# Expert rows transposed by VectorE in 32x32 blocks, by way of DRAM, in place of TensorE transposes

### What does this kernel compute?

```python
x = x + tanh(g_xattn) * cross_attention(layernorm(x), ctx, Wq, Wkv)      # x: 16 x 256 x 512, one head of 512
xn = layernorm(x)
probs = softmax(xn @ gate_w + gate_b, axis=1)                            # over the 256 tokens
vals, idx = top_k(probs, 2)                                              # 2 of 8 experts for each token
h = relu(xn @ w1[e] + b1[e])                                             # each 512 -> 512
h = relu(h @ w2[e] + b2[e])
y = relu(h @ w3[e] + b3[e])
v[e] = sum over the tokens that chose e of vals * y                      # one row of 512 for each expert
out = x + tanh(g_ffn) * (indicator of the chosen experts @ v)
```

### Which lines change?

Tiles 0 to 3 are transposed by TensorE as before, but in the order in which piece `dc` takes the columns dc, dc+4, dc+8, ... of the rows. For tile 4 and on, `row_transposes` is gone from TensorE. SyncE stores the gathered rows to a DRAM buffer (`rows_dram`, two DMAs), and loads them back in four DMAs, one for each quarter of the 512 columns, each into 32 partitions, in pieces of 128 elements (512 bytes). VectorE transposes all 32x32 blocks in one instruction (`et`, in SBUF), and ScalarE and VectorE split `et` as a whole (one instruction each, where they had three for the three banks). Partition p of contraction chunk k then holds another row of w1's contraction than before, so w1 is loaded in that order, in four DMAs of 32 partitions each. The next gather waits for the store of the rows, not for the transposes. TensorE's wait for `et_los` ahead of layer 2 is left out in the loop, since the transposes no longer use the banks of layer 2.

```diff
--- before.py
+++ after.py
@@ -68,6 +68,11 @@
 AHEAD = 4
 
 
+QB = 32
+NQ = P // QB
+BY_BLOCKS = 4
+
+
 
 KNOWN = B - 4
 EARLY = 8
@@ -100,7 +105,10 @@
     xn2_v = xn2_dram.rearrange("(b p c) d -> b p c d", c=RC, p=P)
 
     slot_pair = nc.dram_tensor("slot_pair", (NSLOT, 2), U32).ap()
+
+    rows_dram = nc.dram_tensor("rows_dram", (TILE, D), F32).ap()
     w_dram = [w1, w2, w3]
+    W_IN = [16 * NQ, 16, 16]
     b_dram = [b1, b2, b3]
 
     with ExitStack() as ctx:
@@ -254,6 +262,8 @@
 
             h_hi1 = alloc(ph, "h_hi1", [P, DC, TILE], F32R)
             h_lo1 = alloc(ph, "h_lo1", [P, DC, TILE], F32R)
+            xq = alloc(ph, "xq", [P, TILE // QB, P], F32)
+            et = alloc(ph, "et", [P, DC, TILE], F32)
             h_hi, h_lo = [h_hi0, h_hi1], [h_lo0, h_lo1]
             w_hi, w_lo = [w_hi0, w_hi1, w_hi2], [w_lo0, w_lo1, w_lo2]
 
@@ -335,6 +345,7 @@
         w_his = [sem(f"w_his{n}") for n in range(3)]
         w_los = [sem(f"w_los{n}") for n in range(3)]
         idx_in, wb_in, gathered = sem("idx_in"), sem("wb_in"), sem("gathered")
+        rows_out, xq_in, et_ready = sem("rows_out"), sem("xq_in"), sem("et_ready")
         te_done, et_his, et_los = sem("te_done"), sem("et_his"), sem("et_los")
         l_done = [sem(f"l_done{n}") for n in range(3)]
         relu_done = [sem(f"relu_done{n}") for n in range(2)]
@@ -442,8 +453,14 @@
                 e = sp.value_load(table[0:1, bass.ds(m, 1), 0:1], min_val=0, max_val=E - 1)
 
                 def load():
-                    sp.dma_start(w_raw[n][:], w_dram[n][bass.ds(e, 1)].rearrange("a p c d -> (a p) c d")
-                                 ).then_inc(w_in[n], 16)
+                    if n > 0:
+                        sp.dma_start(w_raw[n][:], w_dram[n][bass.ds(e, 1)].rearrange("a p c d -> (a p) c d")
+                                     ).then_inc(w_in[n], 16)
+                    else:
+
+                        for q in range(NQ):
+                            rows = w_dram[0][bass.ds(e, 1), :, q].rearrange("a (i k) d -> i (a k) d", k=DC)
+                            sp.dma_start(w_raw[0][q * QB:(q + 1) * QB], rows).then_inc(w_in[0], 16)
 
                 if isinstance(m, int) and m == 0:
                     load()
@@ -453,7 +470,7 @@
                 with sp.If(e != previous):
                     load()
                 with sp.Else():
-                    sp.sem_inc(w_in[n], 16)
+                    sp.sem_inc(w_in[n], W_IN[n])
 
             def load_b(n, m):
                 if n < 2:
@@ -505,6 +522,24 @@
             load_w(0, 2)
             load_idx(3)
 
+            def store_rows(m):
+                need(sp, gathered, 16 * TH * (m + 1))
+                wait_alone(sp, "sp")
+                need(sp, xq_in, 16 * NQ * (m - BY_BLOCKS))
+                wait_alone(sp, "sp")
+                full = TILE // P
+                sp.dma_start(rows_dram[0:full * P].rearrange("(c p) d -> p c d", p=P), xg[:, 0:full]).then_inc(rows_out, 16)
+                sp.dma_start(rows_dram[full * P:], xg[0:TILE - full * P, full]).then_inc(rows_out, 16)
+
+            def load_quarters(m):
+                need(sp, rows_out, 32 * (m - BY_BLOCKS + 1))
+                wait_alone(sp, "sp")
+                need(sp, et_ready, m - BY_BLOCKS)
+                wait_alone(sp, "sp")
+                for q in range(NQ):
+                    rows = rows_dram[:, q * P:(q + 1) * P].rearrange("(g b) d -> b g d", b=QB)
+                    sp.dma_start(xq[q * QB:(q + 1) * QB], rows).then_inc(xq_in, 16)
+
             def tile(j, left):
                 if has_tile(1, left):
                     load_w(2, j + 1)
@@ -514,9 +549,13 @@
                     load_b(0, j + 2)
                 if has_tile(3, left):
                     load_w(0, j + 3)
+                    if not isinstance(j, int):
+                        store_rows(j + 3)
                 if has_tile(1, left):
                     load_b(2, j + 1)
                     load_wb(j + 1)
+                if has_tile(3, left) and not isinstance(j, int):
+                    load_quarters(j + 3)
                 if has_tile(4, left):
                     load_idx(j + 4)
 
@@ -525,6 +564,8 @@
             tiles = tiles_in_use(sp)
             for n in range(NSEND):
                 sp.wait_ge(pair_sent[n], 16 * RC * TOPK * sends_by_end(n))
+            store_rows(BY_BLOCKS)
+            load_quarters(BY_BLOCKS)
             tile_pipeline(sp, tile, tiles)
 
             for b in range(B):
@@ -612,7 +653,10 @@
                 need(pool, idx_in, 16 * TH * (m + 1))
                 if isinstance(m, int) and m == 0:
                     pool.wait_ge(xn2_ready, RC * KNOWN + 1)
-                need(pool, te_done, TH * m)
+                if isinstance(m, int) and m <= BY_BLOCKS:
+                    need(pool, te_done, TH * m)
+                else:
+                    need(pool, rows_out, 32 * (m - BY_BLOCKS))
                 wait_alone(pool, "pool")
 
                 rows = xn2_dram[0:KNOWN * S] if isinstance(m, int) and m < EARLY else xn2_dram
@@ -776,7 +820,7 @@
             pipeline(act, batch, *BATCHES)
 
             def split_w(n, m):
-                act.wait_ge(w_in[n], 16 * (m + 1))
+                act.wait_ge(w_in[n], W_IN[n] * (m + 1))
                 need(act, l_done[n], 2 * m)
                 act.activation(w_hi[n][:], w_raw[n][:], ACT.Copy).then_inc(w_his[n], 1)
 
@@ -799,6 +843,10 @@
 
             def et_high(m):
                 need(act, l_done[0], 2 * m)
+                if not isinstance(m, int):
+                    act.wait_ge(et_ready, m - BY_BLOCKS + 1)
+                    act.activation(et_hi[:], et[:], ACT.Copy).then_inc(et_his, TH)
+                    return
                 for c, (a, n) in enumerate(CHUNKS):
                     act.wait_ge(te_done, TH * m + c + 1)
                     act.activation(et_hi[:, :, a:a + n], row_banks(m)[c][:, 0:DC * n].rearrange("p (c s) -> p c s", c=DC),
@@ -1141,7 +1189,17 @@
                     dve.wait_ge(relu_done[n], DC * m + 2 * k + 2)
                     dve.tensor_copy(h_hi[n][:, 2 * k:2 * k + 2], h[:, 2 * k:2 * k + 2]).then_inc(h_his[n], 1)
 
+            def transpose_blocks(m):
+                dve.wait_ge(xq_in, 16 * NQ * (m - BY_BLOCKS + 1))
+                need(dve, et_his, TH * m)
+                dve.transpose(et[:].rearrange("p k (g b) -> p g k b", b=QB),
+                              xq[:].rearrange("p g (i k) -> p g k i", k=DC)).then_inc(et_ready, 1)
+
             def et_low(m):
+                if not isinstance(m, int):
+                    dve.wait_ge(et_his, TH * (m + 1))
+                    dve.tensor_tensor(et_lo[:], et[:], et_hi[:].bitcast(F32), ALU.subtract).then_inc(et_los, TH)
+                    return
                 for c, (a, n) in enumerate(CHUNKS):
                     dve.wait_ge(et_his, TH * m + c + 1)
                     low(et_lo[:, :, a:a + n], row_banks(m)[c][:, 0:DC * n].rearrange("p (c s) -> p c s", c=DC),
@@ -1218,6 +1276,8 @@
                     w_low(1, j + 1)
                     h_high(0, j + 1)
                 if has_tile(2, left):
+                    if not isinstance(j, int):
+                        transpose_blocks(j + 2)
                     w_low(0, j + 2)
                     et_low(j + 2)
                 if has_tile(0, left):
@@ -1440,7 +1500,8 @@
                     if k == 1:
                         need(pe, gt_los, 2 * B)
                 else:
-                    need(pe, et_los, TH * (m + (2 if has_tile(1, left) else 1)))
+                    if isinstance(m, int):
+                        need(pe, et_los, TH * (m + 2))
                     need(pe, relu_done[1], DC * m)
                 if isinstance(m, int) and m == 1:
                     need(pe, relu_done[0], 2 * DC)
@@ -1485,7 +1546,7 @@
                     else:
                         need(pe, relu_done[1], DC * (m - 2) + c + 1)
                     for dc in range(DC):
-                        last = pe.transpose(row_banks(m)[c][:, dc * n:(dc + 1) * n], xg[0:n, c, dc * P:(dc + 1) * P],
+                        last = pe.transpose(row_banks(m)[c][:, dc * n:(dc + 1) * n], xg[0:n, c, dc::DC],
                                             ident[0:n, 0:n])
                     last.then_inc(te_done, 1)
 
@@ -1526,7 +1587,7 @@
                 if has_tile(1, left):
                     layer1_half(j + 1, 0)
                     layer1_half(j + 1, 1)
-                if has_tile(2, left):
+                if has_tile(2, left) and isinstance(j, int):
                     row_transposes(j + 2)
                 if left == 1:
                     layer3_by_parts(j)
@@ -1535,6 +1596,8 @@
                     layer3_half(j, 1)
 
             tile(1, AHEAD + 1)
+
+            pe.wait_ge(et_los, TH * BY_BLOCKS)
             tile_pipeline(pe, tile, tiles_in_use(pe))
 
 
```

### What did one profiled run look like?

The page is one execution under the profiler, slowest core; times in us unless marked ns, Lnnn a source line. Parts: engine busy times, 40 slices in busy tenths (PEclk is TensorE's granted clock), DMA queues, the critical chain, the costliest instruction groups (busy, mean ns, idle before and its releaser), DMA issues.

```text
span 965.6 us, 19081 instructions
## 1 busy us (share of the span) xinstructions
PE 938.5 (97%) x5986; PEld 885.3 (92%) x5986; DVE 657.2 (68%) x1399; ACT 418.9 (43%) x634; POOL 443.6 (46%) x402
## 2 busy tenths in 40 slices
PE   8999999999999979999999999999999999999985
PEld 6989888898888879999999999999999999999981
DVE  5668788877888877866666666666666666666646
ACT  5454444544354453444444444444444444444311
POOL 4224544445343577564444444444444444444213
PEclk9999999999999979999999999999999999999995
DMA  6432322323222532342324555521421421421008
GB/s 230 153 131 92 128 87 87 131 97 121 87 73 80 165 115 62 119 133 89 132 89 132 176 176 176 176 89 45 132 89 45 132 89 45 127 94 47 16 16 348
DMA packets 49619, 109.82 MB, mean 114 GB/s; under 512 B 26032, under 2 KB 26288, under 8 KB 44848
## 3 DMA queue, kind: packets, MB, share of 16 engines
q1 hardware_dynamic: 42160, 92.01, 28.3%
q0 software_dynamic: 7424, 17.38, 5.9%
HBM read 92.25 MB, written 17.11 MB: 113 GB/s over the span
## 4 chain that ended last, share of the span: by engine, by line
PE 91%; DVE 6%; issue 1%; ACT 1%; POOL 1%; DMA 0%; DVEq 0%; POOLq 0%; ACTq 0%
PE bank L1259 27%; PE bank L1260 27%; PE bank L1261 27%; PE bank L1488 3%; DVE x_all L1249 2%; PE bank L1273 1%; PE bank L1330 1%; PE bank L1371 1%; PE bank L1373 1%; DVE x_all L979 0%; DVE st L874 0%; PE bank L1322 0%; DMA wq_raw<-in_wq_t 0%; PE bank L1293 0%; PE bank L1294 0%
## 5 line engine op out<-in xcount | busy, mean ns | idle before, releaser
L630 POOL TENSOR_TENSOR h_lo<-h,h_hi 128x704 fp32r<-128x704 f32 x96 | 170.8, 1780 | 279.6 <-DVE h_hi L1142 279.5
L1259 PE MATMUL bank<-h_hi,w_hi 128*128 128x352 f32 x752 | 246.9, 328 | 2.1 <-DVE base L926 1.1
L1261 PE MATMUL bank<-h_hi,w_lo 128*128 128x352 f32 x752 | 243.3, 324 | 0.0
L1260 PE MATMUL bank<-h_lo,w_hi 128*128 128x352 f32 x752 | 242.4, 322 | 0.0
L882 DVE TENSOR_TENSOR w_lo<-w_raw,w_hi 128x2048 fp32r<-128x2048 f32 x72 | 182.0, 2528 | 57.9 <-ACT w_hi L781 53.5
L781 ACT ACTIVATE w_hi<-w_raw 128x2048 fp32r<-128x2048 f32 x72 | 137.8, 1915 | 115.3 <-PE bank L1261 115.3
L792 ACT ACTIVATE h<-bank,bias 128x352 f32<-128x352 f32 x192 | 95.8, 550 | 207.6 <-PE bank L1261 198.7
L1259 PEld LDWEIGHTS bank<-h_hi,w_hi 128*128 128x128 f32 x752 | 142.4, 189 | 3.1 <-issue 3.0
L1142 DVE CAST h_hi<-h 128x704 fp32r<-128x704 f32 x96 | 51.5, 539 | 137.1 <-ACT h L792 135.7
L1260 PEld LDWEIGHTS bank<-h_lo,w_hi 128*128 128x128 f32 x752 | 142.3, 189 | 0.0
L1261 PEld LDWEIGHTS bank<-h_hi,w_lo 128*128 128x128 f32 x752 | 141.6, 188 | 0.0
(11 more groups left out here) (199 smaller groups left out, 1752.0 us busy)
## 6 DMA issues: line engine op xcount, KB each, us to landing
w_raw<-in_w SPq DMA_DIRECT2D x36, 1024.0 KB, 4.9
wb<-slot_pair SPq DMA_DIRECT2D x24, 352.0 KB, 3.3
xt_raw<-in_x_t SPq DMA_DIRECT2D x16, 512.0 KB, 3.9
c_raw<-in_ctx_t SPq DMA_DIRECT2D x16, 512.0 KB, 3.3
x_all<-in_x SPq DMA_DIRECT2D x16, 512.0 KB, 4.2
xn_dram<-xn SPq DMA_DIRECT2D x16, 512.0 KB, 2.9
out<-x_all SPq DMA_DIRECT2D x16, 512.0 KB, 4.6
xg<-xn_dram,idx POOLq DMA_INDIRECT x72, 5.2
```

Of the source, the lines that this page charges most:

```text
L630: pool.tensor_tensor(h_lo[n][:, 2 * k:2 * k + 2], h[:, 2 * k:2 * k + 2], h_hi[n][:, 2 * k:2 * k + 2].bitcast(F32), ALU.subtract).then_inc( ...
L1259: pe.matmul(out_ap, lh, rh, start=(i == 0), stop=False)
L1260: pe.matmul(out_ap, lh, rl, start=False, stop=False)
L1261: last = pe.matmul(out_ap, ll, rh, start=False, stop=(i == n - 1))
```

### How fast was the old version?

| what | value |
|---|---|
| median of 3 runs | 966.98 us (966.48 to 967.11) |
| the profiled execution | 967.45 us, span 965.6 us |
| mean granted TensorE clock | 0.983 of full speed |
| PE busy | 938.5 us, 97% of the span |
| DVE busy | 657.2 us, 68% |
| ACT busy | 418.9 us, 43% |
| POOL busy | 443.6 us, 46% |
| chain that ended last | PE 91%, DVE 6%, the rest 3% |
| DMA | 109.82 MB, mean 114 GB/s |

### What did the forecast say?

TensorE, busy for all 40.00 us of every window shown, was taken as the loop's bound. Removing 20 x 1.2 = 24 us of transposes, with up to 1 us allowed for lateness, gave 943.5 us, range 940.5 to 950.

### Faster or slower?

Run time went down by 1.7%.

The changed kernel takes 950.19 us (median of 4 runs, 949.02 to 953.95), against 967.05 us of the kernel before (4 runs, 966.48 to 968.23): a ratio of 0.9834, 95% interval 0.9812 to 0.9856. It is faster by 16.9 us, where 23.5 were forecast, and lies just above the range. The profiled execution was the slowest of the four, 953.95 us with a span of 952.2, so its rows probably show more lateness than the median run had.

The account below looks back on a forecast made before the run.

Parts of the forecast that it names:

- What leaves TensorE's stream: In the tile loop, the block of twelve transposes leaves TensorE for tiles 4 to 23: 20 x 1.2 = 24 us gained.
- What VectorE gets: One 128x1408 transpose per tile, some 1.8 us, off TensorE's path; VectorE's load goes from about 15 to about 17 us.
- store and return must end within most of an iteration: Rows' DRAM round trip per tile: queues busy 0.27 to 0.40 get 1.44 MB more; taken to lie off TensorE's path.
- at most 1 us allowed for late starts and for w1's smaller pieces: Allowance of up to 1 us in all, for late starts around tile 4 and w1's load in smaller pieces.
- layer 1 waiting for them: Way to the other side: quarters land so late that layer 1 waits in every iteration; no chance given.

### Why was the forecast right on TensorE's share and wrong on the rows' return?

**What leaves TensorE's stream: right.** The forecast took 1.2 us per tile for the twelve transposes, and 20 tiles. Measured from one start of layer 1 to the next, a tile took 24.27 us before and 23.06 us in every undisturbed tile after: 1.21 us, 24.2 us over 20 tiles. TensorE's clock stood at 1.00 of full speed (2.4 GHz) in the windows of the loop before and after, so no part of the difference per tile is the clock's.

**What VectorE gets: mis-sized, without effect.** The forecast put the transpose at 1.8 us, by the rate of a subtraction. It took 2.74 us for 1408 elements per partition, 1.9 ns each. The Trainium skill, "Vector Engine (DVE) Microarchitecture Reference", section 3.8, says that the transpose path sustains one element per cycle per lane. The measured transpose (32-bit elements, read four apart) is slower than that, if the pace of the subtraction from SBUF beside it, 2.29 us for 2048 elements or 1.1 ns each, is taken for one element per cycle, an estimate; the measurement decides here. With the transposes kept and the round trip through DRAM left out the kernel took 944.44 us; with the round trip kept and the transposes left out 949.47 us. So the work itself cost nothing on the path.

**The step that failed: "store and return must end within most of an iteration", weighed by the DMA queues' busy share and the added bytes alone, with at most 1 us allowed for late starts and for w1's smaller pieces.** Store and return did not end in time in 7 tiles of 20 of the profiled execution, all between 430 and 650 us, and the lateness cost 5.8 us. The main cause of the missing gain is the rows coming back late where weights are reloaded: with all reloads left out and the whole round trip kept the kernel took 944.35 us, 5.8 us less than the changed kernel, and VectorE's waits for the rows fell from 17.4 to 0.9 us. With the reloads cut to a quarter of their bytes it took 944.72 us.

How a reload gets at the rows is seen in SyncE's queue: first an iteration with all three reloads (start us, us, line), then one without any.

```profile
568.76 0.40 SPq L531 DMA_DIRECT2D rows_dram<-xg  x1
...
574.59 1.86 SPq L541 DMA_DIRECT2D xq<-rows_dram  x4
577.39 1.46 SPq L490 DMA_DIRECT2D idx<-slot_pair  x3
581.01 0.34 SPq L457 DMA_DIRECT2D w_raw<-in_w  x1
...
584.50 0.33 SPq L457 DMA_DIRECT2D w_raw<-in_w  x1
...
587.93 2.91 SPq L463 DMA_DIRECT2D w_raw<-in_w  x4
591.36 0.40 SPq L531 DMA_DIRECT2D rows_dram<-xg  x1
...
598.18 1.86 SPq L541 DMA_DIRECT2D xq<-rows_dram  x4
```

The queue of an iteration without reloads:

```profile
796.30 0.39 SPq L531 DMA_DIRECT2D rows_dram<-xg  x1
...
800.52 1.86 SPq L541 DMA_DIRECT2D xq<-rows_dram  x4
803.31 1.46 SPq L490 DMA_DIRECT2D idx<-slot_pair  x3
```

Without reloads the quarters are issued 4.2 us behind the store. With them it is 5.8 and 6.8 us, and from one issue of quarters to the next it is 598.18 - 574.59 = 23.6 us, longer than the 23.06 us that a tile takes: lateness once there does not shrink. SyncE issues quarters, indices, two weights, biases and w1's four DMAs (2.91 us for w1 alone) before it comes to the store at 591.36, 0.5 us behind the last of them. At 16 of the 20 stores SyncE stood waiting for the gathered rows, 46.9 us in all; so its order is only a part of the delay.

With w1 loaded by one DMA of 1 MB again (0.33 us of issue) and all else as in the changed kernel it took 945.55 us, 4.6 us less, of the 5.8 (w1's rows then don't match the order of the transposed rows, so that kernel shows a cost and is no way to write it). How long the rows are under way is counted from the end of GpSimd's last gather issue of a tile to the issue of its quarters. The gather to the store at 591.36 in the changed kernel; then an iteration with three reloads and w1 in one DMA; then one of the kernel without reloads:

```profile
583.75 1.86 POOL L664 DMA_INDIRECT xg<-xn_dram,idx  x1 [0.30 <-issue]
...
599.70 1.88 POOL L664 DMA_INDIRECT xg<-xn_dram,idx  x1 [0.30 <-issue]
...
608.47 0.38 SPq L531 DMA_DIRECT2D rows_dram<-xg  x1
...
612.69 1.86 SPq L541 DMA_DIRECT2D xq<-rows_dram  x4
...
600.22 0.91 POOL L661 DMA_INDIRECT xg<-xn_dram,idx  x1 [0.30 <-issue]
...
603.67 0.38 SPq L528 DMA_DIRECT2D rows_dram<-xg  x1
...
607.84 1.86 SPq L538 DMA_DIRECT2D xq<-rows_dram  x4
```

That is 598.18 - 585.61 = 12.6 us in the changed kernel, 612.69 - 601.58 = 11.1 us with w1 in one DMA, and 607.84 - 601.13 = 6.7 us without reloads. So in these iterations most of the lengthening, 4.4 of 5.9 us, stays when w1 comes in one DMA: it goes with the bytes of the reloads, beside which the gather lands later, and alone it is still nearly hidden. With a quarter of the bytes in as many DMAs it is 608.38 - 600.87 = 7.5 us in such an iteration. The last 1.5 us come with the four DMAs. The loss doesn't split into shares, since either relief is nearly enough: the cycle of store, return and next store is about as long as an iteration where weights are reloaded, and w1's four DMAs of 32 partitions, in pieces of 2 KB, are what puts it over. Whether they do so by the time of their issue on SyncE or by their smaller pieces stays open, as both changed together. The Trainium skill, "DMA: Bandwidth & Descriptors", rules for kernel authors, advises one transfer over 128 partitions rather than two over disjoint halves, since both share the same 16 engines; the run with one DMA for w1 agrees in its direction.

The index load behind the quarters was a suspect too, as GpSimd waited 9.9 us for indices in the profile of the changed kernel. Moving it ahead of the quarters took those waits away and made the kernel slower, 955.66 us, since the quarters were then issued 6.5 us behind the store even without reloads, instead of 4.2. So taking the waits for indices away gave nothing back; what they cost by themselves stays open, since the same move made the round trip longer.

**How lateness reached TensorE: not foreseen.** The forecast looked at the transposed rows alone, about 15 us ahead of layer 1 by its reckoning, and the way to a loss that it named was layer 1 waiting for them. But VectorE works in order: a wait of 5.02 us ahead of the transpose also held up the weighted sum and the next `h_hi`, and TensorE waited for those (1.32 and 1.38 us after that one wait), never for the rows. All its waits in the loop, but the one at the loop's start, follow late transposes in this way: the two waits of VectorE of 4.96 and 5.02 us cost TensorE 2.7 us each, as it idled twice behind each, one of 2.99 us cost 0.9, one of 2.00 us 0.4, and the three under 1.7 us nothing. In the kernel with one DMA for w1, waits of at most 2.8 us left TensorE 0.8 us idle in the whole loop. The second of the two waits behind the one of 5.02 us, 1.38 us for `h_lo`, grew by contention: VectorE's `h_hi` pieces came back to back, so that GpSimd's two `h_lo` ran beside VectorE's `w_lo` and took 5.60 us for both, against 1.71 us for one alone. The Trainium skill, "SBUF — State Buffer", section "SBUF: two separate sides", says that a VectorE operation with two SBUF inputs and a GpSimd operation that reads SBUF hold a shared pair of ports exclusively, each for its whole instruction. The trace agrees: `w_lo` grew too, from 2.29 to 3.79 us, and the three one behind the other would be 1.71 + 2.29 + 1.71 = 5.7 us, which is about the 5.60 measured.

**The sum again.** 967.05 - 24.2 = 942.9 us. TensorE's wait for `et_los`, moved from inside layer 2 to ahead of the loop, stands before the loop's own start-up, and TensorE idles 1.1 us there in the profile of every kernel with the change and not in that of the kernel before (moving it back was not tried): 944.0. The transposes that stayed on TensorE became slower too, 1.37 us for a tile's twelve against 1.15; with both, the loop's layer 1 starts at 422.69 us in the kernel without the round trip, 1.6 us behind the 421.12 of before. The forecast had neither term by name. The kernels without late rows measured 944.35 and 944.44. The changed kernel lies 5.8 us above, at 950.19, and varies by 4.9 us from run to run, where the kernel without reloads varies by 0.5.

### What carries over to other kernels?

An engine's share of busy time says whether new work fits; whether a new round trip fits is read from its chain of issue, landing and next issue against the length of an iteration, in the iteration with the most other transfers, and it must be clearly shorter, or lateness is carried on. Time the issues on the queue's own engine as well: four DMAs in place of one cost 2.6 us of SyncE's order here, ahead of transfers that someone waited for. And when a wait is put into an in-order engine, what stands behind it in that engine's order can come on the path, not only what the wait is for: in the changed kernel two waits of 5 us cost TensorE 2.7 us each, and those under 1.7 us nothing.

### What did the runs show of the hardware?

- A transpose of 32x32 blocks on VectorE, 128x1408 of 32-bit elements from SBUF to SBUF, takes 2.74 us (2.70 to 2.77 over 20).
- TensorE's weight load from columns four apart is slower than from adjacent ones: in the transposes that stayed, 213 ns where it had been 141, and the block of twelve took 1.37 us (404.51 to 405.88) against 1.15 (404.08 to 405.23). The weight loads, from the tile `xg` of the changed kernel:

```profile
L1549 PEld LDWEIGHTS bank<-ident,xg x48: 195/213/225, 333.4 to 405.7; 128*128 128x128 f32 x32, 96*128 96x128 f32 x16
```

- A DMA of 32 partitions with four pieces of 2 KB each is issued in 580 ns, one of 128 partitions with 8 KB each in 333 ns, and one of 32 partitions with a single piece of 2 KB each in 321 ns. The bytes don't set it, since 256 KB took longer than 1 MB; nor does the number of pieces alone, since a quarter of the rows, 32 partitions with 11 pieces of 512 bytes each, is issued in 458 ns.
